# A four-layer graph network on one core: batches of row numbers, packed step words, a third one-hot buffer, and scatters in other places

## The chip, the core and the metric

One core of a Trainium2 chip runs the whole program. The metric is the device time in microseconds, lower is better. Three executions of the kernel before took 12662.42, 12671.33 and 12676.75 us; the median, 12671.33 us, is the time before.

## What is computed

A graph of 6250 nodes with 128 features and 106250 edges (two directions of 50000 drawn edges, and a self-loop for each node) passes through four layers. Each takes relu(layernorm(x)) and adds its result to x.

```python
# 1: three SAGE layers (relu after the first two)
msg_sum = segment_sum(h[src], dst);  h = h @ W_self + (msg_sum / max(deg, 1)) @ W_neigh + b
# 2: attention, four heads
xt = h @ W.T + bias;  alpha = leaky_relu(alpha_src[src] + alpha_dst[dst], 0.2)
ex = exp(alpha - segment_max(alpha, dst)[dst]);  alpha = ex / (segment_sum(ex, dst)[dst] + 1e-16)
out = segment_sum(xt[src] * alpha, dst)
# 3: e2 = e / e_sum[dst] on both directions of each edge; f(y) = segment_sum(y[src] * e2, dst)
k1 = f(x); k2 = f(x + k1/3); k3 = f(x + k2 - k1/3); k4 = f(x + k1 - k2 + k3)
y = x + 0.125 * (k1 + 3 * (k2 + k3) + k4)
# 4: 64 relations
out = relu(segment_sum(h_all[src, etype] * norm, dst) + h_bias + x @ loop_weight)
```

## The kernel before

The edges are first sorted on the chip. VectorE and TensorE compute, chunk by chunk, the row that each edge's record has in two lists; GpSimd then scatters 831 columns of 128 records into list R, 270 columns of runs into a second list, and 831 columns into list F. The row numbers of list R are handed over in batches of 15 chunks of 8 columns.
The SAGE layers and the four Runge-Kutta steps work in 270 groups of 512 edges: TensorE multiplies one-hots (bytes, widened by ScalarE) with node rows to make messages, VectorE scales them into staging, they go to DRAM, GpSimd gathers them in the other order, and TensorE sums them by destination. GpSimd has the scatters of list F in its queue between the gathers of the SAGE layers, 385 after the first layer's, 372 after the second's and 74 after the third's.
The attention layer finds the largest score of each node, then runs a stage of 55 iterations of 16 tiles that computes the shares and sums the scaled rows; there TensorE addresses each tile's sum and its block by numbers that it loads into registers: 28 slots and 4 first blocks at every second iteration, and 16 blocks at each.
The relational layer writes a table of all products and gathers from it.

Of the kernel before, what the change touches and what calls it, by code (L numbers as in the profile page):

```python
# [14 lines left out]
I32 = mybir.dt.int32  # L15
U8 = mybir.dt.uint8
ALU = mybir.AluOpType
# [3 lines left out]
P = 128  # L21
# [34 lines left out]
RING = 4  # L56
# [29 lines left out]
PAD_BLOCKS = 44  # L86
assert TILES % PAD_BLOCKS == 0 and PAD_BLOCKS < BLOCKS
# [18 lines left out]
LOOKED = 4  # L106
# [12 lines left out]
MW = RUN * AUX  # L119
PADDED, SELF = 32768.0, 16384.0  # L120
# [6 lines left out]
BATCH = 15  # L127
WORK_WORDS = max(UNROLL * AUX + 2 * SUM_WORDS, (RING2 + STAGES * GPW) * MW + GPW * GROUP + (BLOCKS + GPW - 1) * AUX)
# [7 lines left out]
FILLS = [0, 385, 757, EC]  # L136


def gnn_kernel(nc, x, src, dst, edge_attr, edge_type, edge_weight, W_self0, W_neigh0, b0, W_self1,
               W_neigh1, b1, W_self2, W_neigh2, b2, coeffs, lin_weight, lin_bias, att_src, att_dst,  # L140
               rel_weight, w_comp, h_bias, loop_weight, out):
    with ExitStack() as ctx:
# [21 lines left out]
        block_dram = dram("block_f", (TILES,), I32)  # L164
        slot_dram = dram("slot_f", (2 * TILES,), I32)
# [26 lines left out]
        begins = {"F": tables[96:97, 0:BLOCKS]}  # L192
        onehot = sb("onehot", [P, UNROLL, P])
# [101 lines left out]
        member_f = [onehot_flat[:, n * GW:(n + 1) * GW] for n in (2, 3)] + [list_words[:, TILES * W:TILES * W + GW]]  # L295
        to_other = [rows_of_list["R"][:, n * GROUPS:(n + 1) * GROUPS] for n in range(2)]
# [69 lines left out]
        tile_ring_i = work[:, 11680:11688].bitcast(I32)  # L366
        tile_cmp = work[:, 11100:11100 + 8 * BLOCKS].rearrange("p (t b) -> p t b", b=BLOCKS)
# [182 lines left out]

        def begins_of(engine, key, b, n):

            _, values = nc.values_load_multi_w_load_instructions(
                begins[key][:, b:b + n], engines=(engine,), min_val=0, max_val=REAL - 1,
                skip_runtime_bounds_check_because="each is a count of at most EDGES edges over P")
            return values
# [50 lines left out]
        def _(sp):  # L607
# [19 lines left out]
            sp.wait_ge(blocks_written, 32)  # L627
            sp.dma_start(slot_of["F"], slot_dram.rearrange("(o t) -> o t", o=1)).then_inc(blocks_loaded, 16)
            sp.wait_ge(windows_ready, 2)
# [121 lines left out]
        def _(pool):  # L751
# [16 lines left out]
            for c in range(EC):  # L768
                if c % (BATCH * CC) == 0:
                    pool.wait_ge(records_ready, c // (BATCH * CC) + 1)  # L770
                if c == LIVE:
                    pool.wait_ge(spare_ready, 1)
                scatter("R", c)
# [50 lines left out]
            pool.wait_ge(records_ready, CELL_CHUNKS // BATCH + CI)  # L824
            pool.wait_ge(spare_ready, 2)
            for r in range(SAGE):
                run_gathers(r)
                for c in range(FILLS[r], FILLS[r + 1]):
                    scatter("F", c)
            pool.wait_ge(blocks_loaded, 16)  # L830
# [22 lines left out]
        def _(act):  # L853
# [101 lines left out]
            def widen(m):  # L955

                for g in range(GROUPS):
                    G1, W1 = GROUPS * m + g, WIN * m + g // GPW
                    if g % GPW == 0:
                        if m in MADE:  # L960
                            act.wait_ge(onet_made, WIN * MADE.index(m) + g // GPW + 1)
                        else:
                            act.wait_ge(onet_landed[W1 % ONETS], 16 * (W1 // ONETS + 1))
                    if G1 >= 2:
                        act.wait_ge(messages_made, G1 - 1)
                    nc.scalar.copy(onet_f[G1 % 2], onet_b[W1 % ONETS][:, g % GPW * GW:(g % GPW + 1) * GW]).then_inc(onet_up, 1)  # L966
                    if g % GPW == GPW - 1 and g >= GPW:
                        store_messages(m, g // GPW - 1)
                    if m == SAGE and g == GROUPS // 2 + GPW - 1:
                        near_out(2)  # L970
                store_messages(m, WIN - 1)
# [13 lines left out]
            act.wait_ge(blocks_loaded, 16)  # L985
# [48 lines left out]
        def _(dve):  # L1034
# [194 lines left out]
            def name_rows_1(t):  # L1229

                dve.wait_ge(cell_chosen, t + 1)
                cols = slice((t + 1 - BATCH) * CC, (t + 1) * CC)
                run, at_run, low, high = (c[:, 0:BATCH * CC] for c in conv_i)
                st(v.tensor_copy(run, cell_pos[:, cols, 0]))
                st(v.tensor_scalar(at_run, run, RUN - 1, None, ALU.bitwise_and))
                st(v.tensor_scalar(run, run, 2, None, ALU.arith_shift_right))
                st(v.tensor_tensor(records_1[:, cols, 1], run, cell_pos[:, cols, 1], ALU.add), False)
                st(v.tensor_scalar(low, run, P - 1, None, ALU.bitwise_and), False)
                st(v.tensor_scalar(high, run, 7, None, ALU.arith_shift_right))
                st(v.scalar_tensor_tensor(out=high, in0=high, scalar=float(RUN), in1=at_run, op0=ALU.mult, op1=ALU.add))  # L1240
                v.scalar_tensor_tensor(out=to_row["R"][:, cols], in0=low, scalar=float(SLOTS1), in1=high, op0=ALU.mult, op1=ALU.add).then_inc(records_ready, 1)
                dve.wait_ge(records_ready, (t + 1) // BATCH)
# [5 lines left out]
            for t in range(CELL_CHUNKS):  # L1248
                if t + 1 < CELL_CHUNKS:
                    run_of_chunk(t + 1)  # L1250
                if t + 2 < CELL_CHUNKS:
                    split_chunk(t + 2)
                choose(t)
                if t % BATCH == BATCH - 1:
                    name_rows_1(t)

            dve.wait_ge(records_ready, CELL_CHUNKS // BATCH)
# [29 lines left out]
            st(v.tensor_scalar(tile_slot, tile_blk, first, None, ALU.subtract))  # L1287
            st(v.tensor_scalar(tile_bank[:, 0, :], tile_slot, 3.0, float(512 - 3 * AUX), ALU.is_ge, ALU.mult), False)
# [32 lines left out]
            dve.wait_ge(records_ready, CELL_CHUNKS // BATCH + CI)  # L1321
# [31 lines left out]
            def norm_relu(k, K=K, parts=(), blocks=slice(0, BLOCKS)):  # L1353
# [13 lines left out]
                v.tensor_scalar(var, var, 1.0 / FEAT, LN_EPS, ALU.mult, ALU.add).then_inc(variance, 1)  # L1367
                dve.wait_ge(root, k + 1)
# [107 lines left out]
            dve.wait_ge(blocks_written, 32)  # L1476
# [84 lines left out]
            def messages_alone(m):  # L1561
# [4 lines left out]
                for g in range(GROUPS):  # L1566
                    if m in MADE and g % GPW == 0 and g // GPW + 2 < WIN:
                        make_onet(m, g // GPW + 2)
                    if m not in MADE and g == GROUPS // 4:
                        st(v.memset(acc_flat, 0.0))  # L1570
# [58 lines left out]
            st(norm_relu(1))  # L1629
            dense(3)  # L1630
            dve.wait_ge(list_loaded, 16)
            st(v.tensor_copy(rows_of_list["F"][:, :], lists["F"][:, :, 1]))
            v.tensor_scalar(rows_of_list["F"][:, :], rows_of_list["F"][:, :], 6, None, ALU.arith_shift_right).then_inc(rows_named, 1)
            dve.wait_ge(rows_named, 1)
            st(v.tensor_scalar(node_base, iota[:, 0:BLOCKS], -float(P), None, ALU.mult), False)
            st(v.tensor_copy(fetch_in[:, 0:REAL], rows_of_list["F"][:, 0:REAL]), False)
            st(v.tensor_copy(fetch_in[:, REAL:], rows_of_list["F"][:, 0:REAL]), False)
            st(v.tensor_copy(nodes_in[:, REAL:], lists["F"][:, 0:REAL, 2]))
            v.tensor_copy(nodes_in[:, 0:REAL], lists["F"][:, 0:REAL, 2]).then_inc(nodes_copied, 1)
# [13 lines left out]
            dve.wait_ge(blocks_loaded, 32)  # L1653
# [82 lines left out]

            for i in range(ITERS + 2):
# [5 lines left out]
                for g in range(UNROLL // RING):  # L1743
                    if i < ITERS:
                        members_of(i, g)
# [73 lines left out]
        def _(pe):  # L1819
# [130 lines left out]
            def look_up(name, w, offsets):  # L1950
                if name != "gat F":
                    offsets["next"] = slots_of(mybir.EngineType.PE, name[-1], w), places_of(mybir.EngineType.PE, name[-1], w)
                    return
                if w % LOOKED == 0:
                    offsets["looked"] = slots_of(mybir.EngineType.PE, name[-1], w, min(LOOKED, WINDOWS - w))
                offsets["next"] = offsets["looked"][w % LOOKED * (WINDOW - 1):(w % LOOKED + 1) * (WINDOW - 1)], None

            def sum_quad(name, w, second, width, offsets):
# [3 lines left out]
                if not second:  # L1962
                    if w == 0:
                        look_up(name, 0, offsets)
                    offsets["slots"], offsets["places"] = offsets["next"]
                    if adds(name):
                        pe.wait_ge(window_stored, m0 + w - 1)
                    elif w % LOOKED == 0:
                        offsets["firsts"] = firsts_of(mybir.EngineType.PE, key, w, min(LOOKED, WINDOWS - w))
# [15 lines left out]
                for j in range(second * QUAD, (second + 1) * QUAD):  # L1985
                    s = (w * WINDOW + j) % UNROLL
                    into = half[:, 0:width] if j == 0 else half[:, bass.ds(offsets["slots"][j - 1], width)]
# [3 lines left out]
                if second and not adds(name):  # L1991
# [3 lines left out]
                    mm(half[:, 0:width], ident[:, :], sums_flat[:, bass.ds(offsets["firsts"][w % LOOKED], width)],  # L1995
# [36 lines left out]
            pe.wait_ge(blocks_loaded, 16)  # L2032
# [9 lines left out]
            def message_group(m, g, kept):  # L2042
# [13 lines left out]
                for j in range(RUN):  # L2056
                    ins = mm(ps[:, G1 % 3, j * P:(j + 1) * P], onet_f[G1 % 2][:, j * P:(j + 1) * P],  # L2057
# [67 lines left out]
            for i in range(ITERS + 2):  # L2125
                if i < ITERS:
                    blk = blocks_of_tiles(mybir.EngineType.PE, i * UNROLL)
                for g in range(UNROLL // RING):
# [9 lines left out]
                    if i < ITERS:  # L2138
# [3 lines left out]
                        for t in range(RING):  # L2142
                            q = g * RING + t
                            ins = mm(ps[:, 6, q * NV:(q + 1) * NV], member4[:, g % 2, t, :],
                                     ADM_PARTS[:, bass.ds(blk[q], 1), :, :].rearrange("p b k h -> p (b k h)"), start=True, stop=True)
# [59 lines left out]
```

## Time and profile before

| | us |
|---|---|
| median of three executions | 12671.33 |
| the profiled execution's own time | 12687.25 |
| its span in the profile | 12685.4 |
| TensorE busy | 9933.5 (78%) |
| VectorE busy | 7953.4 (63%) |
| GpSimd busy | 6473.2 (51%) |
| ScalarE busy | 3668.0 (29%) |

The mean granted clock of TensorE is 0.895 of full speed. In the chain that ended last TensorE has 39% of the span, GpSimd 31%, "issue" 15%, VectorE 7% and DMA 6%. PE is TensorE, DVE VectorE, ACT ScalarE, POOL GpSimd; L763 is line 763 of the kernel before.

### The profile page before, as it was taken

How to read it: one execution, taken by the hardware profiler on the slowest of the kernel's cores; microseconds unless marked ns; L12 is line 12 of the kernel's file. 1: busy time of each engine (PE TensorE's matmuls, PEld its weight loads, DVE VectorE, ACT ScalarE, POOL GpSimd, SP SyncE). 2: the span in 40 equal slices, each digit the busy share in tenths (PEclk: the TensorE clock that was granted, in tenths of full speed). 3: DMA queues.
4: the chain of work that ended last, by engine and by line, in shares of the span. 5: the costliest groups of instructions: out<-in, count | busy, mean ns of one | idle time of the engine just before them, and what ended most of it. 6: DMA issues, size and time to landing. Idle time of an engine off the chain costs nothing.

```text
span 12685.4 us, 200083 instructions
## 1 busy us (share of the span) xinstructions
PE 9933.5 (78%) x68289; PEld 8103.4 (64%) x68289; DVE 7953.4 (63%) x13507; ACT 3668.0 (29%) x6620; POOL 6473.2 (51%) x6676
## 2 busy tenths in 40 slices
PE   6984478858584888665689889989998998998444
PEld 5753467847573333454589779978987898544333
DVE  7776465645365888767689667766876686301334
ACT  2510220502304776432333043205311430353000
POOL 1777767777777777100035704560564156203776
PEclk9966799989897999887899999999999999998555
DMA  1000586846573333222799779978987998775222
GB/s 59 4 3 19 182 254 176 288 138 201 191 217 84 106 106 105 79 76 63 245 319 361 220 257 323 306 205 288 330 279 218 308 328 239 272 299 199 53 53 56
DMA packets 1072948, 2382.72 MB, mean 188 GB/s; under 512 B 199094, under 2 KB 385770, under 8 KB 1044908
## 3 DMA queue, kind: packets, MB, share of 16 engines
q0 software_dynamic: 354208, 926.60, 26.3%
q10 hardware_dynamic: 403392, 811.55, 18.2%
q1 hardware_dynamic: 314444, 632.21, 14.0%
q8 instruction: 604, 9.90, 0.3%
q14 instruction: 300, 2.46, 0.1%
HBM read 1211.28 MB, written 1158.47 MB: 187 GB/s over the span
## 4 chain that ended last, share of the span: by engine, by line
PE 39%; POOL 31%; issue 15%; DVE 7%; DMA 6%; ACT 1%; DVEq 0%; POOLq 0%; ACTq 0%; SPq 0%
PE ps L2057 16%; PE ps L2078 14%; POOL list_f L763 7%; POOL list L763 6%; POOL rows_work L784 6%; POOL rows_work L819 6%; POOL rows_work L795 6%; PE ps L2169 5%; DMA rows_work<-near 2%; DMA rows_work<-messages_R,rows_R 1%; PE ps L1989 1%; DMA rows_work<-messages_F,rows_R 1%; DMA ADM<-near 1%; DVE onehot L1385 1%; PE ps L2070 1%
## 5 line engine op out<-in xcount | busy, mean ns | idle before, releaser
L819 POOL DMA_INDIRECT rows_work<-messages_F,rows_R x1890 | 1803.7, 954 | 3584.0 <-DMA messages_F<-rows_work 2010.3
L2057 PE MATMUL ps<-H,onehot 128*128 x23760 | 3211.4, 286 | 404.2 <-DVE rows_work L1540 107.3
L2057 PEld LDWEIGHTS ps<-H,onehot 128*128 128x128 f32 x23760 | 2926.1, 196 | 602.8 <-issue 579.2
L2078 PE MATMUL ps<-rows_work,onehot 128*128 128x128 f32 (+1 forms) x15840 | 2145.3, 281 | 487.5 <-DMA rows_work<-messages_F,rows_R 289.8
L2078 PEld LDWEIGHTS ps<-rows_work,onehot 128*128 128x128 f32 x15840 | 1980.9, 193 | 618.6 <-issue 589.5
L966 ACT CAST onehot<-rows_work 128x512 f32<-128x512 uint8 x1980 | 1222.8, 618 | 3163.4 <-PE ps L2057 2110.4
L1540 DVE TENSOR_TENSOR rows_work<-ps,list_words 128x512 f32<-128x512 f32 x2160 | 1484.1, 688 | 488.7 <-PE ps L2057 488.6
L1548 DVE TENSOR_TENSOR onehot<-ps,list_words 128x512 f32<-128x512 f32 x1980 | 1354.3, 687 | 635.7 <-PE ps L2078 632.0
L784 POOL DMA_INDIRECT rows_work<-rel_table,rows_F x832 | 786.9, 946 | 967.3 <-DMA rel_table<-list_words 714.0
L1989 PE MATMUL ps<-rows_work,onehot 128*128 128x132 f32 (+1 forms) x3520 | 698.7, 361 | 722.7 <-DVE rows_work L1398 525.5
L819 POOL DMA_INDIRECT rows_work<-messages_R,rows_R x1080 | 1021.1, 945 | 389.8 <-issue 289.7
L2078 PE MATMUL ps<-rows_work,list_words 128*128 128x128 f32 (+1 forms) x7920 | 1102.6, 283 | 100.1 <-issue 30.3
L1989 PEld LDWEIGHTS ps<-rows_work,onehot 128*128 128x128 f32 x3520 | 617.4, 260 | 847.6 <-issue 840.5
L763 POOL DMA_INDIRECT list<-list_words,rows_R x831 | 813.9, 979 | 543.8 <-issue 272.0
L2078 PEld LDWEIGHTS ps<-rows_work,list_words 128*128 128x128 f32 x7920 | 965.5, 192 | 182.0 <-issue 172.5
L795 POOL DMA_INDIRECT rows_work<-gat_table,rows_work x880 | 866.8, 985 | 268.7 <-issue 266.4
L1559 DVE TENSOR_TENSOR rows_work<-ps,rows_work 128x396 f32 x990 | 565.0, 571 | 650.9 <-PE ps L2078 649.4
L763 POOL DMA_INDIRECT list_f<-list_words,rows_F x831 | 829.7, 998 | 276.1 <-issue 276.1
L889 ACT ACTIVATE rows_work<-ident,rows_work 128x128 f32<-128x128 f32 x2640 | 794.8, 387 | 353.7 <-DVE rows_work L1038 353.7
L966 ACT CAST onehot<-ADM 128x512 f32<-128x512 uint8 x990 | 612.3, 618 | 803.0 <-PE ps L2057 798.4
L2119 PE MATMUL ps<-rows_work,onehot 128*128 128x512 f32 x1760 | 792.6, 593 | 0.0
L1536 DVE TENSOR_SCALAR rows_work<-ps 128x512 f32<-128x512 f32 x810 | 544.3, 688 | 247.7 <-PE ps L2057 246.1
(350 smaller groups left out, 10892.9 us busy)
## 6 DMA issues: line engine op xcount, KB each, us to landing
messages_F<-rows_work ACTq DMA_DIRECT2D x630, 792.0 KB
messages_R<-rows_work ACTq DMA_DIRECT2D x360, 792.0 KB
rel_table<-list_words SPq DMA_DIRECT2D x196, 1024.0 KB, 3.8
rows_work<-onet SPq DMA_DIRECT2D x480, 192.0 KB
gat_rows<-rows_work SPq DMA_DIRECT2D x220, 264.0 KB, 2.1
rows_work<-gat_rows SPq DMA_DIRECT2D x220, 264.0 KB, 2.7
ADM<-onet SPq DMA_DIRECT2D x240, 192.0 KB
rows_work<-near SPq DMA_DIRECT2D x180, 192.0 KB
```

What stands on the lines that cost most here:

```text
L763: pool.indirect_dma_start(out=list_dram[key], out_offset=bass.IndirectOffsetOnAxis(ap=to_row[key][:, c:c + 1], axis=0), in_=lists["F"][0:E ...
L784: pool.indirect_dma_start(out=ring3[:, t % RING_TILES, 0:FEAT], out_offset=None, in_=from_table, in_offset=bass.IndirectOffsetOnAxis(ap=ro ...
L795: pool.indirect_dma_start(out=rows[:, t % UNROLL, :], out_offset=None, in_=gat_table, in_offset=bass.IndirectOffsetOnAxis(ap=rows_of_all[: ...
L819: pool.indirect_dma_start(out=ring2[:, G2 % RING2, :], out_offset=None, in_=rows_dram[PASSES[r]], in_offset=bass.IndirectOffsetOnAxis(ap=t ...
L889: ins = nc.scalar.mul(diag[:, t % (2 * QUAD), h, :], ident[:, :], share[:, t, h:h + 1])
L966: nc.scalar.copy(onet_f[G1 % 2], onet_b[W1 % ONETS][:, g % GPW * GW:(g % GPW + 1) * GW]).then_inc(onet_up, 1)
L1540: v.tensor_tensor(into[:, :, 0:FEAT].rearrange("p j (h c) -> p j h c", h=HEADS), ps[:, G1 % 3, :].rearrange("p (j h c) -> p j h c", j=RUN, ...
L1548: v.tensor_tensor(member_f[G2 % 3].rearrange("p (j e) -> p j e", j=RUN), numbers_ps.unsqueeze(1).to_broadcast([P, RUN, P]), records_of(0 i ...
L1989: ins = mm(into, onehot[:, s, :], of, start=False, stop=True, skip_group_check=True)
L2057: ins = mm(ps[:, G1 % 3, j * P:(j + 1) * P], onet_f[G1 % 2][:, j * P:(j + 1) * P], hflat[:, bass.ds(of, FEAT)], start=True, stop=True)
L2078: ins = mm(into, member, ring2[:, G2 % RING2, j * AUX:j * AUX + width], start=False, stop=True, skip_group_check=True)
L2119: ins = mm(ps[:, t % (2 * QUAD), :], onehot[:, t % (2 * QUAD), :], diag[:, t % (2 * QUAD), :, :].rearrange("p h e -> p (h e)"), start=Fals ...
```

## The change

Row numbers of list R: the batches end at chunks 1, 2, 4, 8, 15, 22, 30 and then at every fifteenth, where before all had 15 chunks. Scatters of list F: 42 stand ahead of the first gathers, 367 after the first layer's, 367 after the second's and 55 after the third's. In the share stage one word for each window of eight tiles holds the first block and seven steps; TensorE loads ten words at every fifth iteration and works out blocks and places by shifts, masks, products and sums in registers. VectorE makes each group's member one-hot in the share stage one group earlier. Passes of messages of kind F use three widened one-hot buffers. The zeros of the sums' accumulator are written in twelve parts over twelve groups. The naming of list F's rows moves from behind the fourth dense product to the middle of the layer norm ahead of it (the lines at the old place are gone, and are not shown).

```diff
+STEPPED = 10
...
+SUMMED = (BLOCKS + GPW - 1) * AUX
+CLEARS = 12
...
+BATCH_ENDS = [1, 2, 4, 8, 15, 22] + list(range(30, CELL_CHUNKS + 1, BATCH))
...
-FILLS = [0, 385, 757, EC]
+FILLS = [42, 409, 776, EC]
...
+        alone_onet_f = onet_f + [member_f[1]]
+
+        def onet_of(m, g):
+            return alone_onet_f[g % 3] if PASSES[m] == "F" else onet_f[g % 2]
...
+        def window_steps(engine, w, kept):
+
+            if w % STEPPED == 0:
+                _, values = nc.values_load_multi_w_load_instructions(
+                    steps_of[:, w:w + min(STEPPED, WINDOWS - w)], engines=(engine,), min_val=0, max_val=(1 << 27) - 1,
+                    skip_runtime_bounds_check_because="each is a first block of six bits and seven steps of three bits")
+                for n, value in enumerate(values):
+                    kept[w + n] = value
+
+        def step_of_tile(kept, t):
+
+            w, j = t // WINDOW, t % WINDOW
+            return ((kept[w] >> (6 + 3 * (j - 1))) & 7).with_bounds(min_val=0, max_val=WINDOW - 1)
+
+        def first_of_window(kept, w):
+            return (kept[w] & 63).with_bounds(min_val=0, max_val=BLOCKS - 1)
+
+        def block_of_tile(kept, t):
+
+            first = first_of_window(kept, t // WINDOW)
+            return first if t % WINDOW == 0 else (first + step_of_tile(kept, t)).with_bounds(min_val=0, max_val=BLOCKS - 1)
+
+        def place_of_tile(kept, t):
+
+            step = step_of_tile(kept, t)
+            bank = ((step * 11) >> 5).with_bounds(min_val=0, max_val=SLOT_BANKS - 1)
+            return (step * AUX + bank * (512 - 3 * AUX)).with_bounds(min_val=0, max_val=2 * 512 + AUX)
...
-                if c % (BATCH * CC) == 0:
-                    pool.wait_ge(records_ready, c // (BATCH * CC) + 1)
+                if c == 0 or c % CC == 0 and c // CC in BATCH_ENDS:
+                    pool.wait_ge(records_ready, 1 + (BATCH_ENDS.index(c // CC) + 1 if c else 0))
...
+            for c in range(FILLS[0]):
+                scatter("F", c)
...
-                    if G1 >= 2:
+                    if PASSES[m] == "R":
                         act.wait_ge(messages_made, G1 - 1)
-                    nc.scalar.copy(onet_f[G1 % 2], onet_b[W1 % ONETS][:, g % GPW * GW:(g % GPW + 1) * GW]).then_inc(onet_up, 1)
+                    elif g >= 3:
+                        act.wait_ge(messages_made, G1 - 2)
+                    elif m and g == 0:
+                        act.wait_ge(messages_made, G1)
+                    elif m and g == 2:
+                        act.wait_ge(group_summed, GROUPS * m)
...
-                cols = slice((t + 1 - BATCH) * CC, (t + 1) * CC)
-                run, at_run, low, high = (c[:, 0:BATCH * CC] for c in conv_i)
+                n = BATCH_ENDS.index(t + 1)
+                begin = BATCH_ENDS[n - 1] if n else 0
+                cols = slice(begin * CC, (t + 1) * CC)
+                run, at_run, low, high = (c[:, 0:(t + 1 - begin) * CC] for c in conv_i)
...
-                if t % BATCH == BATCH - 1:
+                if t + 1 in BATCH_ENDS:
...
+            st(v.scalar_tensor_tensor(out=step_f[:, 0:1], in0=tile_slot[:, 1:2], scalar=64.0, in1=first, op0=ALU.mult, op1=ALU.add))
+            for j in range(2, WINDOW - 2):
+                st(v.scalar_tensor_tensor(out=step_f[:, 0:1], in0=tile_slot[:, j:j + 1], scalar=float(8 << 3 * j), in1=step_f[:, 0:1], op0=ALU.mult, op1=ALU.add))
+            st(v.scalar_tensor_tensor(out=step_f[:, 1:2], in0=tile_slot[:, WINDOW - 1:], scalar=8.0, in1=tile_slot[:, WINDOW - 2:WINDOW - 1], op0=ALU.mult, op1=ALU.add))
+            st(v.tensor_copy(step_i, step_f))
+            st(v.tensor_scalar(step_i[:, 1:2], step_i[:, 1:2], 6 + 3 * (WINDOW - 3), None, ALU.logical_shift_left))
+            st(v.tensor_tensor(step_i[:, 1:2], step_i[:, 1:2], step_i[:, 0:1], ALU.bitwise_or))
...
+                if between is not None:
+                    between()
...
-                    if m not in MADE and g == GROUPS // 4:
-                        st(v.memset(acc_flat, 0.0))
+                    if m not in MADE and 0 <= g - GROUPS // 4 < CLEARS:
+                        n, size = g - GROUPS // 4, SUMMED // CLEARS
+                        st(v.memset(acc_flat[:, n * size:(n + 1) * size], 0.0), n == CLEARS - 1)
...
+            def name_rows_f():
+
+                dve.wait_ge(list_loaded, 16)
+                st(v.tensor_copy(rows_of_list["F"][:, :], lists["F"][:, :, 1]))
+                v.tensor_scalar(rows_of_list["F"][:, :], rows_of_list["F"][:, :], 6, None, ALU.arith_shift_right).then_inc(rows_named, 1)
+                dve.wait_ge(rows_named, 1)
+                st(v.tensor_scalar(node_base, iota[:, 0:BLOCKS], -float(P), None, ALU.mult), False)
+                st(v.tensor_copy(fetch_in[:, 0:REAL], rows_of_list["F"][:, 0:REAL]), False)
+                st(v.tensor_copy(fetch_in[:, REAL:], rows_of_list["F"][:, 0:REAL]), False)
+                st(v.tensor_copy(nodes_in[:, REAL:], lists["F"][:, 0:REAL, 2]))
+                v.tensor_copy(nodes_in[:, 0:REAL], lists["F"][:, 0:REAL, 2]).then_inc(nodes_copied, 1)
+
+            st(norm_relu(1, between=name_rows_f))
             dense(3)
...
+            members_of(0, 0)
...
-                    if i < ITERS:
-                        members_of(i, g)
+                    coming = i * (UNROLL // RING) + g + 1
+                    if coming < ITERS * (UNROLL // RING):
+                        members_of(coming // (UNROLL // RING), coming % (UNROLL // RING))
...
-                if w % LOOKED == 0:
-                    offsets["looked"] = slots_of(mybir.EngineType.PE, name[-1], w, min(LOOKED, WINDOWS - w))
-                offsets["next"] = offsets["looked"][w % LOOKED * (WINDOW - 1):(w % LOOKED + 1) * (WINDOW - 1)], None
...
-                        offsets["firsts"] = firsts_of(mybir.EngineType.PE, key, w, min(LOOKED, WINDOWS - w))
...
-                    into = half[:, 0:width] if j == 0 else half[:, bass.ds(offsets["slots"][j - 1], width)]
+                    if j == 0:
+                        into = half[:, 0:width]
+                    else:
+                        into = half[:, bass.ds(place_of_tile(offsets, w * WINDOW + j) if name == "gat F" else offsets["slots"][j - 1], width)]
...
-                    mm(half[:, 0:width], ident[:, :], sums_flat[:, bass.ds(offsets["firsts"][w % LOOKED], width)],
+                    mm(half[:, 0:width], ident[:, :], sums_flat[:, bass.ds(first_of_window(offsets, w) * AUX, width)],
...
-                    ins = mm(ps[:, G1 % 3, j * P:(j + 1) * P], onet_f[G1 % 2][:, j * P:(j + 1) * P],
+                    ins = mm(ps[:, G1 % 3, j * P:(j + 1) * P], onet_of(m, g)[:, j * P:(j + 1) * P],
...
-                    blk = blocks_of_tiles(mybir.EngineType.PE, i * UNROLL)
+                    for w in (2 * i, 2 * i + 1):
+                        window_steps(mybir.EngineType.PE, w, offsets)
...
-                                     ADM_PARTS[:, bass.ds(blk[q], 1), :, :].rearrange("p b k h -> p (b k h)"), start=True, stop=True)
+                                     ADM_PARTS[:, bass.ds(block_of_tile(offsets, i * UNROLL + q), 1), :, :].rearrange("p b k h -> p (b k h)"), start=True, stop=True)
```

## Rows read from the trace of the kernel before

**Rows 1.** Waits of all engines, whole span: us in total, times, longest us.
```profile
PE ps L2078 <- DMA rows_work<-messages_F,rows_R: 306.3, 52, 128.5
...
POOL list L763 <- DVE rows_R L1241: 271.8, 1, 271.8
...
PE ps L1989 <- issue: 173.1, 28, 6.6
...
PE ps L2057 <- DVE rows_work L1540: 107.3, 61, 7.3
...
PE ps L2132 <- DVE H L1717: 56.6, 48, 9.0
...
POOL rows_work L819 <- DVE rows_R L1619: 51.9, 1, 51.9
```

**Rows 2.** Line 1241, the last step of naming a batch: times and durations.
```profile
L1241 DVE SCALAR_TENSOR_TENSOR rows_R<-rows_work x7: 282/283/284, 273.3 to 777.3; 128x120 int32<-128x120 int32 x7
```

**Rows 3.** Share stage, 5180 to 5960 us: length, busy by engine, clock, DMA.
```profile
core 0: us, PE busy (x) PEld busy (x) DVE busy (x) ACT busy (x) POOL busy (x), PEclk, DMA share, GB/s
5180.00:5960.00 780.00, 468.43 (x3959) 399.01 (x3960) 516.84 (x1235) 254.97 (x377) 0.00 (x0) 0.83 0.27 74
```

More of the change, by code:

```diff
@@ L86 @@
 PAD_BLOCKS = 44
+STEPPED = 10
+assert (BLOCKS - 1) < 64 and WINDOW == 8 and all((s * 11) >> 5 == s // 3 for s in range(WINDOW))
 assert TILES % PAD_BLOCKS == 0 and PAD_BLOCKS < BLOCKS
@@ L105 @@
 CELLS = BLOCKS * BLOCKS
-LOOKED = 4
 GPW = 3
@@ L119 @@
 MW = RUN * AUX
+SUMMED = (BLOCKS + GPW - 1) * AUX
+CLEARS = 12
+assert SUMMED % CLEARS == 0
 PADDED, SELF = 32768.0, 16384.0
@@ L127 @@
 BATCH = 15
+BATCH_ENDS = [1, 2, 4, 8, 15, 22] + list(range(30, CELL_CHUNKS + 1, BATCH))
+assert BATCH_ENDS[-1] == CELL_CHUNKS and all(b - a <= BATCH for a, b in zip([0] + BATCH_ENDS, BATCH_ENDS))
 WORK_WORDS = max(UNROLL * AUX + 2 * SUM_WORDS, (RING2 + STAGES * GPW) * MW + GPW * GROUP + (BLOCKS + GPW - 1) * AUX)
@@ L164, in gnn_kernel @@
         block_dram = dram("block_f", (TILES,), I32)
+        step_dram = dram("step_f", (WINDOWS,), I32)
         slot_dram = dram("slot_f", (2 * TILES,), I32)
@@ L192, in gnn_kernel @@
         begins = {"F": tables[96:97, 0:BLOCKS]}
+        steps_of = tables[96:97, 64:64 + WINDOWS]
         onehot = sb("onehot", [P, UNROLL, P])
@@ L366, in gnn_kernel @@
         tile_ring_i = work[:, 11680:11688].bitcast(I32)
+        step_f = work[:, 11692:11694]
+        step_i = work[:, 11696:11698].bitcast(I32)
         tile_cmp = work[:, 11100:11100 + 8 * BLOCKS].rearrange("p (t b) -> p t b", b=BLOCKS)
@@ L626, in _ @@
             sp.dma_start(block_dram.rearrange("(p j) -> p j", j=8), tile_blk_i[0:TILES // 8, :]).then_inc(blocks_written, 16)
-            sp.wait_ge(blocks_written, 32)
+            sp.dma_start(step_dram.rearrange("(p j) -> p j", j=1), step_i[0:WINDOWS, 1:2]).then_inc(blocks_written, 16)
+            sp.wait_ge(blocks_written, 48)
             sp.dma_start(slot_of["F"], slot_dram.rearrange("(o t) -> o t", o=1)).then_inc(blocks_loaded, 16)
+            sp.dma_start(steps_of, step_dram.rearrange("(o t) -> o t", o=1)).then_inc(blocks_loaded, 16)
             sp.wait_ge(windows_ready, 2)
@@ L823, in _ @@
             scatter_list_2()
-            pool.wait_ge(records_ready, CELL_CHUNKS // BATCH + CI)
+            pool.wait_ge(records_ready, len(BATCH_ENDS) + CI)
             pool.wait_ge(spare_ready, 2)
+            for c in range(FILLS[0]):
+                scatter("F", c)
             for r in range(SAGE):
@@ L829, in _ @@
                     scatter("F", c)
-            pool.wait_ge(blocks_loaded, 16)
+            pool.wait_ge(blocks_loaded, 32)
             pool.wait_ge(nodes_copied, 1)
@@ L963, in widen @@
                             act.wait_ge(onet_landed[W1 % ONETS], 16 * (W1 // ONETS + 1))
-                    if G1 >= 2:
+                    if PASSES[m] == "R":
                         act.wait_ge(messages_made, G1 - 1)
-                    nc.scalar.copy(onet_f[G1 % 2], onet_b[W1 % ONETS][:, g % GPW * GW:(g % GPW + 1) * GW]).then_inc(onet_up, 1)
+                    elif g >= 3:
[4 more added lines that the diff above has]
+                        act.wait_ge(group_summed, GROUPS * m)
+                    nc.scalar.copy(onet_of(m, g), onet_b[W1 % ONETS][:, g % GPW * GW:(g % GPW + 1) * GW]).then_inc(onet_up, 1)
                     if g % GPW == GPW - 1 and g >= GPW:
@@ L984, in _ @@
             copy_turned(3)
-            act.wait_ge(blocks_loaded, 16)
+            act.wait_ge(blocks_loaded, 32)
             act.wait_ge(nodes_copied, 1)
@@ L1241, in name_rows_1 @@
                 v.scalar_tensor_tensor(out=to_row["R"][:, cols], in0=low, scalar=float(SLOTS1), in1=high, op0=ALU.mult, op1=ALU.add).then_inc(records_ready, 1)
-                dve.wait_ge(records_ready, (t + 1) // BATCH)
+                dve.wait_ge(records_ready, n + 1)
             dve.wait_ge(cell_counted, CHUNKS + CU)
@@ L1253, in _ @@
                 choose(t)
-                if t % BATCH == BATCH - 1:
+                if t + 1 in BATCH_ENDS:
                     name_rows_1(t)
-            dve.wait_ge(records_ready, CELL_CHUNKS // BATCH)
+            dve.wait_ge(records_ready, len(BATCH_ENDS))
             spare = to_row["R"][:, LIVE:EC]
@@ L1320, in _ @@
                 st.leave(CI)
-            dve.wait_ge(records_ready, CELL_CHUNKS // BATCH + CI)
+            dve.wait_ge(records_ready, len(BATCH_ENDS) + CI)
             spare = to_row["F"][:, LIVE:EC]
@@ L1351, in over_heads, with norm_relu @@
                 return a.rearrange("p b h -> p (b h)").unsqueeze(2).to_broadcast([P, BLOCKS * HEADS, HC])
-            def norm_relu(k, K=K, parts=(), blocks=slice(0, BLOCKS)):
+            def norm_relu(k, K=K, parts=(), blocks=slice(0, BLOCKS), between=None):
                 mean, var, dev, inv = (stat[:, n, blocks] for n in range(4))
@@ L1475, in _ @@
             dve.wait_ge(x_loaded, 32)
-            dve.wait_ge(blocks_written, 32)
+            dve.wait_ge(blocks_written, 48)
             dve.wait_ge(windows_written, 32)
@@ L1626, in _ @@
             st(v.tensor_tensor(X[:, :, :], X[:, :, :], H[:, :, :], ALU.add))
-            st(norm_relu(1))
-            dense(3)
[L1631 to L1639, printed above, removed]
+            def name_rows_f():
[9 more added lines that the diff above has]
+            st(norm_relu(1, between=name_rows_f))
+            dense(3)
             for vec, into in ((a_src, PEAK[:, :, :]), (a_dst, ADM[:, :, 0:HEADS])):
@@ L1651, in _ @@
             v.tensor_scalar(never, ident[:, :], -BIG, None, ALU.mult).then_inc(peak_consts, 1)
-            dve.wait_ge(blocks_loaded, 32)
+            dve.wait_ge(blocks_loaded, 48)
             def peak_largest(q, j, blk):
@@ L1952, in look_up @@
                     offsets["next"] = slots_of(mybir.EngineType.PE, name[-1], w), places_of(mybir.EngineType.PE, name[-1], w)
-                    return
-                if w % LOOKED == 0:
-                    offsets["looked"] = slots_of(mybir.EngineType.PE, name[-1], w, min(LOOKED, WINDOWS - w))
-                offsets["next"] = offsets["looked"][w % LOOKED * (WINDOW - 1):(w % LOOKED + 1) * (WINDOW - 1)], None
             def sum_quad(name, w, second, width, offsets):
@@ L1964, in sum_quad @@
                         look_up(name, 0, offsets)
-                    offsets["slots"], offsets["places"] = offsets["next"]
+                    if name != "gat F":
+                        offsets["slots"], offsets["places"] = offsets["next"]
                     if adds(name):
                         pe.wait_ge(window_stored, m0 + w - 1)
-                    elif w % LOOKED == 0:
-                        offsets["firsts"] = firsts_of(mybir.EngineType.PE, key, w, min(LOOKED, WINDOWS - w))
                     cleared = SLOTS * AUX // SLOT_BANKS
@@ L2030, in dense @@
                         ins.then_inc(dense_out, 1)
-            pe.wait_ge(blocks_loaded, 16)
+            pe.wait_ge(blocks_loaded, 32)
             pe.wait_ge(windows_loaded, 32)
```

## The prediction

> The time is a sum of stages that follow one another, so I price each where it ends.
>
> Row numbers. GpSimd waits 271.8 us for the first batch and then scatters without a pause [rows 1]. A batch of fifteen chunks takes VectorE 84 us, (777.3 - 273.3) / 6 [rows 2], 5.6 us a chunk, while GpSimd needs about 10 us for eight columns. With a first batch of one chunk it starts 78 us earlier; small batches and their extra naming stall it some 10 us: 68 gained.
>
> Scatters. GpSimd has one real hole afterwards, 51.9 us before the first gathers [rows 1]. The 42 scatters fill it, about 53 us at 1.27 us each, and TensorE's 128.5 us wait in a later layer shows that GpSimd sets the pace there [rows 1]: 51 gained. Faster messages are worth nothing in these layers.
>
> Shares. In 780 us VectorE is busy 516.84 us and TensorE 468.43 us at a clock of 0.83 [rows 3]. TensorE stands still 173.1 us in 28 holes while it loads numbers, and 56.6 us for one-hots [rows 1]. The packed words take the big loads away, the one-hot ahead takes most of the second. Shifts and masks on TensorE's queue give some back, and VectorE's busy time forbids more than 263. I count 180.
>
> Messages from the fourth pass on. The zeros stall TensorE about 7 us at a time, three times; with the third buffer 25 gained [rows 1].
>
> 12671 - 68 - 51 - 180 - 25 = 12347, rounded to 12350.
>
> The strongest way to slower is the register arithmetic: some ten operations for each of 880 tiles, right ahead of its matmuls; if they cost 0.4 us more per tile than they hide, the share stage loses 350 us instead of winning 180, and the time is about 12880.
>
> Predicted 12350 us, range 12240 to 12480; chances 0.94 faster by over 0.2%, 0.03 within, 0.03 slower.

## The result, and the profile after

| | before | after |
|---|---|---|
| median, us | 12672.69 (4 executions) | 12308.14 (4 executions) |
| profiled span, us | 12685.4 | 12306.0 |
| mean granted clock | 0.895 | 0.891 |

The ratio is 0.9715, with a 95% interval of 0.9703 to 0.9727; the medians differ by 364.6 us. The two profiled spans differ by 379.4 us. Here they are, cut at events that every kernel has. A, B and so on name the stages. "Scored rows" are the gathers ahead of the share stage; the last column is what the stage won.

| stage | before | after | won |
|---|---|---|---|
| A: start to GpSimd's first scatter | 274.5 | 174.3 | 100.2 |
| B: to the last scatter of list F | 3658.7 | 3623.6 | 35.1 |
| C: to the last gather of scored rows | 1221.5 | 1230.7 | -9.2 |
| D: to the end of the share stage | 823.9 | 784.8 | 39.1 |
| E: Runge-Kutta, to the last gather of runs | 4910.5 | 4697.5 | 213.0 |
| F: to the end | 1796.3 | 1795.1 | 1.2 |

First the waits of the kernel after over the whole span (us in total, times, longest); they answer to [rows 1].

```profile
POOL list L808 <- DVE rows_R L1296: 174.4, 2, 171.6
...
PE ps L2146 <- DMA rows_work<-messages_F,rows_R: 432.5, 38, 161.5
...
PE ps L2057 <- DVE rows_work L1465: 110.4, 50, 3.1
...
PE ps L2125 <- DVE rows_work L1604: 77.7, 56, 7.9
...
PE ps L2213 <- issue: 41.7, 246, 0.3
...
PE ps L2201 <- DVE H L1785: 8.7, 1, 8.7
```

The first batch comes at 171.6 us in place of 271.8. The large holes of the share stage are gone (of L2057's idle time ended by "issue" 2.0 us are left), and so are the waits for member one-hots (56.6 before, 8.7 now). But two new rows stand beside them: 110.4 us of waits for scaled rows (21.0 before), and 246 small holes ahead of the block products. TensorE's wait behind GpSimd's scatters grew from 128.5 to 161.5 us: the messages end earlier there, and find GpSimd as late as ever.

Now the naming of a batch in the kernel after, which answers to [rows 2]: twelve in place of seven.

```profile
L1296 DVE SCALAR_TENSOR_TENSOR rows_R<-rows_work x12: 166/245/284, 173.3 to 802.2; 128x120 int32<-128x120 int32 x5, 128x8 int32<-128x8 int32 x2, 128x56 int32<-128x56 int32 x2, 128x16 int32<-128x16 int32 x1
```

And 680 us of the share stage in both kernels (columns as in [rows 3]), the kernel before first.

```profile
5230.00:5910.00 680.00, 412.44 (x3516) 351.92 (x3517) 457.22 (x1091) 225.47 (x332) 0.00 (x0) 0.84 0.28 77
```
```profile
5100.00:5780.00 680.00, 511.05 (x3692) 427.02 (x3691) 484.50 (x1140) 240.25 (x348) 0.00 (x0) 0.83 0.29 80
```

3692 matmuls in place of 3516 is a rate 5% higher, although TensorE is shown as busy for 99 us more.

The stage that won most is stage E. This is TensorE's weight load and ScalarE's widening in a pass of the kernel before that makes messages and no sums beside them (start, length, operation, idle time before it and what ended it):

```profile
7419.93 1.86 PEld L2057 LDWEIGHTS ps<-H,onehot 128*128 128x128 f32 x16 [0.34 <-issue]
...
7421.13 0.62 ACT L966 CAST onehot<-rows_work 128x512 f32<-128x512 uint8 x1 [0.69 <-PE ps L2057]
...
7422.08 1.92 PEld L2057 LDWEIGHTS ps<-H,onehot 128*128 128x128 f32 x16 [0.29 <-issue]
...
7424.27 1.88 PEld L2057 LDWEIGHTS ps<-H,onehot 128*128 128x128 f32 x16 [0.27 <-issue]
```

And the same in the kernel after:

```profile
7189.83 8.12 PEld L2125 LDWEIGHTS ps<-H,onehot 128*128 128x128 f32 x72
7190.14 0.69 DVE L1604 TENSOR_TENSOR rows_work<-ps,list_words 128x512 f32<-128x512 f32 x1 [0.20 <-PE ps L2125]
7191.03 0.62 ACT L1019 CAST onehot<-rows_work 128x512 f32<-128x512 uint8 x1 [0.28 <-PE ps L2125]
7191.03 0.69 DVE L1604 TENSOR_TENSOR rows_work<-ps,list_words 128x512 f32<-128x512 f32 x1 [0.20 <-PE ps L2125]
7191.92 0.69 DVE L1604 TENSOR_TENSOR rows_work<-ps,list_words 128x512 f32<-128x512 f32 x1 [0.20 <-PE ps L2125]
```

A group is eight loads. Before, two groups took 2.15 to 2.19 us from start to start, with a hole after every sixteenth load; after, 72 loads run without a hole, and VectorE starts on a new group every 0.89 us. Over a longer stretch of that pass, the kernel before first (columns as in [rows 3]):

```profile
7360.00:7640.00 280.00, 257.06 (x1928) 233.48 (x1927) 171.96 (x242) 148.77 (x241) 0.00 (x0) 0.97 0.86 289
```
```profile
7130.00:7370.00 240.00, 230.43 (x1974) 226.18 (x1975) 171.66 (x259) 149.51 (x246) 0.00 (x0) 0.98 0.96 342
```

The matmul row was at 92% before (257.06 of 280) and is at 96% after; the weight loads went from 83% to 94%. The Trainium skill's page "Trainium Kernel Development and Optimization", section "Best Practices", advises to judge the distance to the limit by MFU (the share of the peak arithmetic that is done) and by the share of time of the weight loads, and not by that of the matmuls. The trace agrees: before, the matmul row showed 8% of idle time and the row of weight loads 17%, and this kind of pass then became 19% faster (1928 matmuls in 280 us, 1974 in 240). What is near its limit next shows beside it: the mean busy share of the DMA engines rose from 0.86 to 0.96, and in these 240 us VectorE waited 25.6 us, 38 times, for the stores of messages, a wait that the 280 us of the kernel before do not show.

### The profile page after: what moved, and what is told of

It reads as the page before. It is cut to its first block, busy times and chain, and to the rows that moved or that the text cites. A ratio compares the mean times of both kernels' runs of the same rounds, so it can differ in the third digit from the quotient of the medians.

```text
span 12306.0 us, 202503 instructions
## 1 busy us (share of the span) xinstructions
PE 9786.3 (80%) x68289; PEld 8065.6 (66%) x68289; DVE 7939.8 (65%) x13611; ACT 3657.1 (30%) x6620; POOL 6476.7 (53%) x6676
## 4 chain that ended last, share of the span: by engine, by line
PE 41%; POOL 33%; issue 15%; DVE 6%; DMA 5%; ACT 0%; DVEq 0%; POOLq 0%; ACTq 0%; SPq 0%
PE ps L2146 16%; PE ps L2125 14%; POOL list_f L808 7%; POOL list L808 6%; POOL rows_work L829 6%; POOL rows_work L840 6%; PE ps L2238 5%; POOL rows_work L864 5%; POOL list L849 2%; PE ps L2057 2%; DMA rows_work<-messages_R,rows_R 1%; DMA rows_work<-messages_F,rows_R 1%; PE ps L2138 1%; DMA rows_work<-near 1%; PE ps L2213 1%
## 5 line engine op out<-in xcount | busy, mean ns | idle before, releaser
L2125 PE MATMUL ps<-H,onehot 128*128 x23760 | 2958.5, 279 | 299.0 <-ACT onehot L1019 91.8
L2125 PEld LDWEIGHTS ps<-H,onehot 128*128 128x128 f32 x23760 | 2813.4, 195 | 357.6 <-issue 352.7
L2146 PEld LDWEIGHTS ps<-rows_work,onehot 128*128 128x128 f32 x15840 | 1985.9, 193 | 740.5 <-issue 714.9
L2057 PE MATMUL ps<-rows_work,onehot 128*128 128x132 f32 (+1 forms) x3520 | 739.7, 374 | 646.5 <-DVE rows_work L1462 531.0
L2057 PEld LDWEIGHTS ps<-rows_work,onehot 128*128 128x128 f32 x3520 | 655.2, 269 | 776.4 <-issue 762.8
L1612 DVE TENSOR_TENSOR list_words<-ps,list_words 128x512 f32<-128x512 f32 x990 | 674.3, 681 | 34.8 <-PE ps L2146 23.8
```

What stands on the lines that cost most here:

```text
L1612: v.tensor_tensor(member_f[G2 % 3].rearrange("p (j e) -> p j e", j=RUN), numbers_ps.unsqueeze(1).to_broadcast([P, RUN, P]), records_of(0 i ...
L2057: ins = mm(into, onehot[:, s, :], of, start=False, stop=True, skip_group_check=True)
L2125: ins = mm(ps[:, G1 % 3, j * P:(j + 1) * P], onet_of(m, g)[:, j * P:(j + 1) * P], hflat[:, bass.ds(of, FEAT)], start=True, stop=True)
L2146: ins = mm(into, member, ring2[:, G2 % RING2, j * AUX:j * AUX + width], start=False, stop=True, skip_group_check=True)
```

## The experiments

The medians of three of these kernels rest on executions that lie 54 to 104 us apart, so the stages of the profiled execution, one for each kernel, are given as well, in us; an edit should move only the stage that it touches.

| kernel | median | A | B | D | E |
|---|---|---|---|---|---|
| before | 12672.69 | 274.5 | 3658.7 | 823.9 | 4910.5 |
| after | 12308.14 | 174.3 | 3623.6 | 784.8 | 4697.5 |
| two one-hot buffers | 12519.91 | 176.1 | 3652.6 | 782.4 | 4893.3 |
| one memset | 12340.12 | 174.2 | 3617.3 | 781.0 | 4719.1 |
| loads, no words | 12368.58 | 176.1 | 3673.4 | 818.0 | 4704.2 |
| one-hots at the old place | 12355.34 | 176.1 | 3618.0 | 782.8 | 4698.1 |
| old batches and scatters | 12388.60 | 257.2 | 3629.4 | 781.5 | 4690.3 |
| no register arithmetic | 12120.12 (one) | 176.1 | 3613.9 | 616.5 | 4687.2 |

### Two one-hot buffers

```diff
-            return alone_onet_f[g % 3] if PASSES[m] == "F" else onet_f[g % 2]
+            return onet_f[g % 2]
...
-                    if PASSES[m] == "R":
+                    if G1 >= 2:
                         act.wait_ge(messages_made, G1 - 1)
```

> The changed kernel with two widened one-hot buffers in every pass, as before the change. From the last scored row of the attention layer on, the change won 213 us. Theory: the third buffer won most of it, as a group of messages alone took 1.075 us with two buffers (2.15 us for two) and 0.896 us with three, 48 us in each of three passes of 270 groups, and a like amount in the pass ahead of them: 12308 + 145 to 200, so 12450 to 12510. Rival: the zeros in parts won it, as the single memset held up TensorE and the transfers around it: then this run stays below 12350.

Measured: 12519.91 us (12508.06 to 12535.02), ratio to before 0.9875 (0.9858 to 0.9891). Stage E gives back 195.8 of its 213.0 us. The expectation named 12510 as its upper end. In the profiled execution another 29.0 us are in stage B, but slower messages do not explain them: they lie ahead of the first gathers, where GpSimd waits longer for VectorE's row numbers, as it also does in the kernel with loads, which has three buffers. These are GpSimd's waits from 170 to 1400 us in the changed kernel, with two buffers, and with loads:

```profile
POOL list L808 <- DVE rows_R L1296: 174.4, 2, 171.6
POOL list L849 <- DVE rows_R L1557: 22.5, 1, 22.5
```
```profile
POOL list L808 <- DVE rows_R L1290: 186.1, 2, 173.4
POOL list L849 <- DVE rows_R L1551: 45.2, 1, 45.2
```
```profile
POOL list L809 <- DVE rows_R L1297: 189.9, 2, 173.4
POOL list L850 <- DVE rows_R L1558: 61.7, 1, 61.7
```

From the first scatter of the runs to the last of list F the kernel with two buffers took 2504.3 us, the changed one 2512.1. In a pass of this kernel that answers to the two stretches above, the rate is back near the old one, 1978 matmuls in 280 us:

```profile
7250.00:7530.00 280.00, 262.89 (x1978) 238.18 (x1976) 175.46 (x261) 152.07 (x246) 0.00 (x0) 0.99 0.89 298
```

In stage E, then, the third buffer is the cause of 195.8 of the 213.0 us, and it is the main cause of the whole gain.

### One memset

```diff
-                    if m not in MADE and 0 <= g - GROUPS // 4 < CLEARS:
-                        n, size = g - GROUPS // 4, SUMMED // CLEARS
-                        st(v.memset(acc_flat[:, n * size:(n + 1) * size], 0.0), n == CLEARS - 1)
+                    if m not in MADE and g == GROUPS // 4:
+                        st(v.memset(acc_flat, 0.0))
```

> The changed kernel with the accumulator's zeros in one memset, as before the change. Theory (third buffer): three waits of about 7 us come back on the path, less the twelve short ones, 12315 to 12330. Rival (zeros in parts won the Runge-Kutta stage): 12450 or more.

Measured: 12340.12 us (12320.70 to 12379.68), ratio 0.9746 (0.9724 to 0.9769). The median is above the range that was expected, but two of the four executions are not (12320.70 and 12323.79), and stage E rises by 21.6 us, three times 7.2. The zeros in parts are worth about that much.

### Loads in place of words

```diff
-                        into = half[:, bass.ds(place_of_tile(...) if name == "gat F" else offsets["slots"][j - 1], width)]
+                        into = half[:, bass.ds(offsets["slots"][j - 1], width)]
...
-                    for w in (2 * i, 2 * i + 1):
-                        window_steps(mybir.EngineType.PE, w, offsets)
+                    blk = blocks_of_tiles(mybir.EngineType.PE, i * UNROLL)
```

> The changed kernel, but TensorE loads slots, first blocks and blocks of the share stage as before the change; the one-hots stay ahead. The share stage won 39 us of the 173 us of holes that the large loads left. Theory A (the register arithmetic and its waits ate the rest): the loads cost about what the words cost, 12290 to 12340. Theory B (the earlier one-hots hold up the scaled rows, and ate the rest): the 173 us of holes come back, on top of the new waits for scaled rows, 12400 to 12480.

Measured: 12368.58 us (12346.00 to 12399.78), ratio 0.9752 (0.9735 to 0.9770): between the two ranges. The profiled execution is the longest of the four, and 50 us of its excess are in stage B, where the edit changes nothing: GpSimd's waits for row numbers, shown above, are 13.7 us longer at the second wait for a batch (16.5 against 2.8) and 39.2 us longer ahead of the runs (61.7 against 22.5). Stage D takes 818.0 us, 33 more than after. So the words are worth 33 us in the profiled executions, although the holes are back in full (waits of this kernel over the whole span; L2063 sums the rows):

```profile
PE ps L2063 <- issue: 172.1, 27, 6.6
PE ps L2063 <- DVE rows_work L1466: 79.8, 55, 2.8
```

### One-hots at the old place

```diff
-            members_of(0, 0)
...
-                    coming = i * (UNROLL // RING) + g + 1
-                    if coming < ITERS * (UNROLL // RING):
-                        members_of(coming // (UNROLL // RING), coming % (UNROLL // RING))
+                    if i < ITERS:
+                        members_of(i, g)
```

> The changed kernel with the packed words, but the member one-hots of the share stage made at their old place, not one group earlier. Theory A (the register arithmetic ate the gain): the earlier one-hots were worth something, 12308 to 12360. Theory B (the earlier one-hots stand ahead of the scaled rows on VectorE; TensorE's waits for scaled rows rose from 21 to 110 us): those 90 us come back, less some of the old waits of 57 us, 12220 to 12290.

Measured: 12355.34 us, ratio 0.9761 (0.9723 to 0.9798), but with executions from 12299.31 to 12403.21 the median says little. Stage D took 782.8 us against 784.8: the earlier one-hots are worth nothing measurable. They trade one wait for another. In 680 us of the stage (5095 to 5775 us) this kernel shows

```profile
PE ps L2199 <- DVE H L1785: 65.8, 42, 1.7
PE ps L2211 <- issue: 40.9, 239, 0.3
PE ps L2055 <- DVE rows_work L1465: 20.4, 44, 0.6
```

and the changed kernel (5100 to 5780 us)

```profile
PE ps L2057 <- DVE rows_work L1465: 100.4, 45, 2.4
PE ps L2213 <- issue: 37.5, 223, 0.3
```

65.8 us of waits for member one-hots became 80.0 us more of waits for scaled rows (100.4 - 20.4). Theory B named that trade rightly, but it is not what ate the gain.

### Old batches and scatters

```diff
-BATCH_ENDS = [1, 2, 4, 8, 15, 22] + list(range(30, CELL_CHUNKS + 1, BATCH))
+BATCH_ENDS = list(range(BATCH, CELL_CHUNKS + 1, BATCH))
...
-FILLS = [42, 409, 776, EC]
+FILLS = [0, 385, 757, EC]
```

> The changed kernel with batches of fifteen chunks and with the scatters of list F at 0, 385, 372 and 74 ahead of and behind the gathers, both as before the change. Theory (GpSimd's queue sets the end of the whole front): its first scatter comes 100 us later, the 52 us hole ahead of the first gathers comes back, and nothing behind the last scatter of list F changes: 12308 + 100 + 35, so 12420 to 12470. Rival (VectorE or TensorE would have held up the front anyway): under 12380.

Measured: 12388.60 us (12383.08 to 12393.84), ratio 0.9779 (0.9762 to 0.9795): 80 us above the changed kernel, less than the theory said, and 9 us over the rival's bound. Both halves were too high. The first scatter starts at 257.2 us, 82.9 later and not 100, and of these the changed kernel had lost 10.6 again by the first scatter of the runs (1285.8 us, here 1358.1): there the row numbers hold GpSimd up, as the rival said, but only by that much. From the first scatter of the runs to the last of list F it takes 2528.5 us, the changed kernel 2512.1, the kernel before 2557.4. GpSimd's hole ahead of the first gathers is not 51.9 us here but 19.2; the third buffer, which this kernel has, shortens the pass that the gathers wait for (GpSimd's waits, 1230 to 1850 us; the hole is the longest, 19.2):

```profile
POOL rows_work L864 <- issue: 37.2, 60, 19.2
```

### No register arithmetic

Place and block are constants in this kernel, so its sums of the share stage land in wrong places; the first block of a window is still worked out.

```diff
-                        into = half[:, bass.ds(place_of_tile(...) if name == "gat F" else ..., width)]
+                        at = 512 if j >= QUAD else 0
+                        into = half[:, at:at + width] if name == "gat F" else half[:, bass.ds(offsets["slots"][j - 1], width)]
...
-                                     ADM_PARTS[:, bass.ds(block_of_tile(offsets, i * UNROLL + q), 1), :, :]...
+                                     ADM_PARTS[:, i * UNROLL % 32 + q:i * UNROLL % 32 + q + 1, :, :]...
```

> The changed kernel without the register arithmetic that picks place and block in the share stage: both are constants, so the sums of that stage are left out of the computation in their right places; the words are still loaded, and the first block of each window is still worked out. From the last gather of scored rows to the stage's end the kernel before took 824 us, the changed one 785. Theory A (the arithmetic and the waits that it makes ate the gain of 173 us of holes): this stage takes 660 to 710 us. Rival (VectorE and the round trip of the one-hots through four engines set the pace, whatever TensorE's queue does): 760 to 785 us.

Measured: 12120.12 us, one execution. Stage D took 616.5 us, 168.3 less than in the changed kernel, and below what theory A named. This is one iteration's start in it (TensorE alone):

```profile
5434.53 0.31 PE L2214 MATMUL ps<-H 128*128 128x24 bf16 x4
5434.68 0.59 PE L2202 MATMUL ps<-H 128*128 128x128 bf16 x4
5435.06 0.73 PE L2038 MATMUL ps<-naught 128*128 128x396 bf16 x3
5435.63 1.06 PE L2058 MATMUL ps<-rows_work,onehot 128*128 128x132 f32 x8
5436.55 0.26 PE L2214 MATMUL ps<-H 128*128 128x24 bf16 x4
```

In the changed kernel the four block products stand apart:

```profile
5436.05 0.48 PE L2213 MATMUL ps<-H 128*128 x2
5436.68 0.18 PE L2213 MATMUL ps<-H 128*128 x1 [0.15 <-issue]
5437.04 0.18 PE L2213 MATMUL ps<-H 128*128 x1 [0.18 <-issue]
5437.08 0.38 PE L2201 MATMUL ps<-H 128*128 128x128 bf16 x4
```

Four such products take 0.26 us without arithmetic and 1.17 us with it (5436.05 to 5437.22). The edit removes more than sums: with constants the matmuls need no address from a register either. In the kernel without arithmetic VectorE is the busiest engine, with 541.00 of 600 us:

```profile
5100.00:5700.00 600.00, 396.64 (x3680) 347.03 (x3679) 541.00 (x1154) 230.67 (x347) 0.00 (x0) 0.87 0.35 99
```

## Why the total was right and its terms were not

The forecast was 12350 us, with a range of 12240 to 12480; measured were 12308. The main cause of the gain is the third buffer for widened one-hots: with two buffers again, and all else as changed, the kernel took 12519.91 us instead of 12308.14, and the Runge-Kutta stage 195.8 us more. The forecast had priced it at almost nothing. Its total held by luck, because the share stage was priced 141 us too high and the messages 188 us too low. In the order of the forecast:

**Small first batches, 68 us forecast** (a start 78 us earlier, less 10 us of stalls). The mechanism held. With the old batches and the old places of the scatters put back, GpSimd's first scatter started at 257.2 us instead of 174.3: 82.9 us for fourteen chunks and their naming. About ten of them were lost again. The stalls between the small batches were 2.8 us, and 12.7 and 16.5 us in the profiled executions of two kernels with the same batches, one with two buffers again and one with the register loads again; and GpSimd then waited 22.5 us for the row numbers of the runs, where it waits 15.0 with the old batches. The scatters of the runs started 72.3 us earlier (1285.8 against 1358.1 us).
In the profiled execution of the kernel before, the first scatter came another 17 us later, at 274.5. Its TensorE got 366 matmuls done between 180 and 240 us, where the run with the old batches got 562, and matmuls of one shape (49x98 f32) took 406 ns on average against 293. No edit explains that, nor does the granted clock, 1.00 there against 0.90; its cause stays open.

**Scatters ahead of the first gathers, 51 us forecast.** The step was that 42 scatters fill a hole of 51.9 us in GpSimd's work, and that faster messages are worth nothing in the SAGE layers. From the first scatter of the runs to the last of list F the profiled executions took

| | old places | new places |
|---|---|---|
| two buffers | 2557.4 | 2504.3 |
| three buffers | 2528.5 | 2512.1 |

The five kernels with new places and three buffers lie between 2510.1 and 2512.3 us. With two buffers the new places won 53.1 us, as forecast. With the third buffer, which shortens the message pass that ends the hole, 19.2 us of the hole were left, and the new places won 16.4. So the two edits share one gain of 45.3 us, and do not add up. That faster messages are worth nothing there is true with the scatters at their new places, and false at the old ones, where the third buffer won 28.9 us. (The two kernels with two buffers also differ in their batches, which lie ahead of this stretch.)

**The naming of list F's rows, not priced.** Between the last scatter of list F and the first gather of scored rows the changed kernel took 97.7 us and the kernel before 87.8. GpSimd copies rows of the lists there: three of its copies took 6.3 to 7.1 us in the changed kernel, against two of 4.0 and 7.1 us before, where the others took 0.9. In all six other kernels that name the rows at the new place the stretch took 96.2 to 97.7 us. No run put this edit back alone, so that it is the cause is not shown.

**Share stage, 180 us forecast, 39 measured (823.9 to 784.8 us).** The failed step is the one that shifts and masks in registers give only some of the gain back. They gave back nearly all. With place and block as constants the stage took 616.5 us, so arithmetic in registers, with the use of its results as addresses, costs 168.3 us, close to the 173.1 us of holes that the loads had cost. That kernel has 3960 register instructions less on TensorE's queue (the totals differ by 4065, of which 105 are matmul records that its trace lacks): 42 ns for each, with records of 36 ns (`ALU_OP`) and 65 ns (`FUSED_REGOPS`) ahead of the block products. 1650 of them, those that go with an address, the kernel before had too. VectorE was busy for 541 of 600 us in it, so the stage could hardly have become shorter, and the price of an instruction may be higher than this. It is one execution. With the loads put back and the one-hots left ahead the stage took 818.0 us: the words alone are worth 33 us. With the one-hots at their old place it took 782.8 us, so removing the 56.6 us of waits for one-hots bought nothing. VectorE made them earlier by making the scaled rows later, and TensorE's waits for those grew from 20.4 to 100.4 us in 680 us.

**Messages, 25 us forecast, 213 measured (4910.5 to 4697.5 us).** This is the term that was mis-sized most. The forecast took its price from TensorE's waits for VectorE, 107.3 us over all passes: three waits of 7 us for the zeros, and 4 us for the third buffer. The zeros were priced rightly: in one memset again they cost 21.6 us. The third buffer was not: with two buffers again the Runge-Kutta stage took 195.8 us more. It was hidden because TensorE's row looked full (257 of 280 us busy), and its waits for ScalarE, 102.6 us in 50 times, looked as small as those for VectorE. The evidence stood in two other rows of the kernel before, over the whole span:

```profile
ACT onehot L966 <- PE ps L2057: 2908.8, 2935, 353.3
...
PEld ps L2057 <- issue: 579.2, 949, 19.0
```

ScalarE waited for TensorE in 2935 of 2970 widenings, and the weight loads stood still 949 times, which the profile puts down to "issue" and not to ScalarE. The second row tells more: with three buffers the loads' idle time fell to 352.7 us in 291 waits, with two again it was 540.2 in 907, while ScalarE still waited 2409 times with three.
The cycle of one buffer can be read from the rows of weight loads and widenings of the kernel before. In the order of the instructions, the loads of a group started at 7419.93 us; the widening that writes the next one-hot into the same buffer started at 7421.13, 1.20 us later; it took 0.62 us; and the loads that read it started at 7422.08, 0.33 us after its end. That is 2.15 us in which two buffers serve two groups, while TensorE needs 0.89 us for a group at full rate, 1.79 for two. Three buffers serve three groups in the same cycle, 2.68 us at full rate, so it no longer holds TensorE up. The difference, 0.18 us for each of 270 groups in four such passes of the Runge-Kutta stage, makes 194 us, and 195.8 were measured.
The Trainium skill's page "Perfetto Trace Analysis", section "Summary: the profiler window per engine type", says that for an instruction of ScalarE the time before it starts to compute and the time until its semaphore update is seen elsewhere are not part of what the profiler reports. The trace agrees: between the end of the widening and the loads that had to wait for it stand 0.33 us, in which ScalarE's row is empty and the row of weight loads stands still for 0.29.

**The way to slower.** The forecast named it: ten register operations for each tile, which would make the kernel slower if they cost 0.4 us a tile more than they hide. The place was right and the count too high. The trace has 4.5 instructions for each of 880 tiles, and they cost 0.19 us a tile. That was nearly the whole gain of the stage: 39.1 us more, and it would have won nothing.

## What to carry to other kernels

Count the cycle of a shared buffer, not the waits of its consumer: take the time from the consumer's start until the producer may write again, add the producer's time and the time until the consumer starts on it, and compare the sum with what the consumer needs for as many pieces as there are buffers. Here 2.15 us stood against 1.79 for two buffers and 2.68 for three, however full the consumer's row looked. Price register arithmetic ahead of a matmul by instruction count, and compare it with the loads it replaces; on TensorE's queue it was not free here. When two edits aim at the same hole, or one wait is shortened by delaying another output of the same engine, their gains don't add.

## What the runs showed of the hardware

- Register instructions on TensorE's queue cost 42 ns each in the sum (168.3 us for 3960), and four small products between them ran in 1.17 us instead of 0.26.
- A row of matmuls shown 92% busy could still run 20% faster: 2.15 us for two groups became 1.79 us (twice 0.89) at granted clocks of 0.97 and 0.98.
- The kernels with one memset, with loads in place of words and with the old order of one-hots spread over 59, 54 and 104 us in four executions each, the changed kernel over 10 us. With the old order of one-hots the two executions near 12400 us had mean granted clocks of 0.882 and 0.884, the other two had 0.892.
- The front of the program, which none of these edits touches, followed the granted clock. In six profiled executions with the new batches the mean granted clock between 180 and 1250 us was 0.78, 0.76, 0.75, 0.75, 0.72 and 0.72, and the last batch was named at 741.2, 783.0, 802.2, 800.8, 842.1 and 857.3 us. In the last two GpSimd waited 45.2 and 61.7 us for the row numbers of the runs, in the others 15.0 to 22.5. Why the clock differed is open.
